# Three expert tiles laid into attention's last step, and thirteen low weight parts in one row

## What was changed

The early table counts 12 batches, not 11. Its count is copied in step 15 and its small VectorE operations stand between the parts of step 16 and not in a row at the end of step 15. The loop makes no low weight parts any more: the parts 3 to 15 are made in a row at the end of step 16 (before: 5 in the loop, 4 in step 16, 4 in step 17). Step 18, which holds only the routing of batch 15, is dropped from TensorE, ScalarE and VectorE, and its pieces stand between the first three tiles of the expert phase. The activation written ahead to bring in Gelu's table is dropped, and batch 15's Exp now stands between two Gelus.

```diff
-EARLY, EARLY_BATCHES = 12, 11
+EARLY, EARLY_BATCHES = 12, 12
-        def attention_steps(eng, step, lead, lag):
+        def attention_steps(eng, step, lead, lag, left=0):
...
-            for c in range(first + AU * turns, B + lag):
+            for c in range(first + AU * turns, B + lag - left):
                 step(0, c)
...
-        LOW_STEPS = {2: (0,), 3: (1,), 4: (2,), B: (8, 9, 10, 11), B + 1: (12, 13, 14, 15)}
+        LOW_STEPS = {2: (0,), 3: (1,), 4: (2,), B: range(3, 2 * E)}
...
-                if not isinstance(i, int):
+                if isinstance(i, int) and c == EARLY_BATCHES:
                     mm = nc.tensor.matmul(ps_early, ones_b, seen[:, par, 0, :], start=True, stop=True)
...
-            attention_steps(pe, step, 0, 3)
-            pe.wait_ge(seen_next_ok, B)
-            nc.tensor.matmul(ps_cnt, ones_b, seen[:, B % 2, 0, :], start=True, stop=True).then_inc(cnt_mm, 1)
+            attention_steps(pe, step, 0, 3, 1)
...
             pe.wait_ge(early, EARLY_STEPS)
-            expert_steps(pe, estep, lambda part, i: experts(pe, part, i))
+            head = experts(pe, "head", 0)
+            estep(0, 0, head)
+            estep(0, 1, head)
+            transpose_xn2(0, B - 1)
+            logits(0, B - 1)
+            estep(0, 2, head)
+            positions(0, B - 1)
+            pe.wait_ge(seen_next_ok, B)
+            nc.tensor.matmul(ps_cnt, ones_b, seen[:, B % 2, 0, :], start=True, stop=True).then_inc(cnt_mm, 1)
+            expert_steps(pe, estep, lambda part, i: experts(pe, part, i), 3, head)
...
+            early_behind = {residual: early_tiles_of_expert, ln2_stats: early_tiles_up_to, top_experts: early_table_ends,
+                            one_hot: early_table_past, row_max: early_table_experts, rows_low: early_table_done,
+                            weight_first: early_table_tiles, slot_by_expert: early_table_rows}
...
-                if isinstance(i, int) and c == B - 1:
-                    early_counts()
...
+                    if isinstance(i, int) and c == EARLY_BATCHES + 3 and part == slot_by_expert:
+                        early_counts()
+                    if isinstance(i, int) and c == EARLY_BATCHES + 4 and part in early_behind:
+                        early_behind[part]()
...
-                    if c == B - 1:
-                        early_table_ends()
-                        early_table_tiles()
-                        early_table_rows()
...
-                elif c % 2 == 1:
-                    weights_low(i + LOOP_WEIGHTS)
...
-            expert_steps(dve, estep)
+            estep(0, 0, None)
+            at_end = [part for part, ahead in parts if ahead == -3]
+            routed = at_end.index(rows_low) + 1
+            for part in at_end[:routed]:
+                part(0, B - 1)
+            estep(0, 1, None)
+            for part in at_end[routed:]:
+                part(0, B - 1)
+            dve.wait_ge(cnt_mm, 1)
+            nc.vector.tensor_tensor(tail_i[:], ps_cnt[0:1, :], cf_sb[0:1, CF_BASE:CF_BASE + E], ALU.add).then_inc(tab, 1)
+            nc.vector.tensor_scalar(cnt_i[:], ps_cnt, float(TR - 1), None, ALU.add).then_inc(tab, 1)
+            table_part(0)
+            table_part(1)
+            expert_steps(dve, estep, begun=2)
...
-            attention_steps(act, step, 0, 3)
-            nc.scalar.activation(eg[:, 0, 0:1], eg[:, 0, 0:1], ACT.Gelu)
+            attention_steps(act, step, 0, 3, 1)
...
             act.wait_ge(early, EARLY_STEPS)
-            expert_steps(act, estep, lambda part, i: experts(act, part, i))
+            head = experts(act, "head", 0)
+            estep(0, 0, head)
+            normalize2(0, B - 1)
+            copy_x2T(0, B - 1)
+            estep(0, 1, head)
+            rows_high(0, B - 1)
+            gap_exp(0, B - 1)
+            rows_first_expert(0, B - 1)
+            expert_steps(act, estep, lambda part, i: experts(act, part, i), 2, head)
```

More of the change, by code:

```diff
@@ L358, in attention_steps, with expert_steps @@
                     step(i, c)
-            for c in range(first + AU * turns, B + lag):
+            for c in range(first + AU * turns, B + lag - left):
                 step(0, c)
         EU = EXPERT_UNROLL
-        def expert_steps(eng, step, prepare=lambda part, i: None):
-            got = prepare("head", 0)
-            for c in range(-2, EXPERT_HEAD):
+        def expert_steps(eng, step, prepare=lambda part, i: None, begun=0, got=None):
+            for c in range(begun, EXPERT_HEAD):
                 step(0, c, got)
@@ L986, in early_counts, with early_tiles_of_expert @@
                 nc.vector.tensor_copy(early_i[:], ps_early).then_inc(early, 1)
-            def early_table_ends():
+            def early_tiles_of_expert():
                 dve.wait_ge(early, 1)
@@ L991, in early_table_ends, with early_tiles_up_to @@
                                         ALU.logical_shift_right).then_inc(early, 1)
+            def early_tiles_up_to():
                 dve.wait_ge(early, 2)
@@ L995, in early_table_ends, with early_table_past @@
                                         ALU.mult).then_inc(early, 1)
+            def early_table_ends():
                 dve.wait_ge(early, 3)
                 nc.vector.tensor_reduce(early_ends[:], early_upto[:], AX.X, ALU.add).then_inc(early, 1)
-            def early_table_tiles():
+            def early_table_past():
                 tiles = cf_sb[:, CF_TILE:CF_TILE + EARLY]
@@ L1005, in early_table_tiles, with early_table_experts @@
                 nc.vector.tensor_scalar(early_capped[:], early_ends[:], float(EARLY), None, ALU.min).then_inc(early, 1)
+            def early_table_experts():
                 dve.wait_ge(early, 6)
@@ L1012, in early_table_tiles, with early_table_done @@
                                                in1=early_capped[:], op0=ALU.min, op1=ALU.subtract).then_inc(early, 1)
-            def early_table_rows():
+            def early_table_done():
                 dve.wait_ge(early, 9)
@@ L1018, in early_table_rows, with early_table_tiles @@
                 nc.vector.tensor_copy(head_experts[:], tile_expert[0:1, 0:EARLY]).then_inc(early, 1)
+            def early_table_tiles():
                 dve.wait_ge(early, 11)
@@ L1021, in early_table_rows @@
                                         ALU.subtract).then_inc(early, 1)
+            def early_table_rows():
                 dve.wait_ge(early, 14)
@@ L1077, in _ @@
             ln1_shifts(2)
[L1078 to L1084, removed]
+            attention_steps(dve, step, 0, 3, 1)
             ex, span = tile_expert[0:1, :], EXPERT_TURNS * EU
@@ L1200, in estep @@
                     split_hidden(i, c)
-                if isinstance(i, int):
+                if isinstance(i, int) and c >= 2:
                     table_part(c)
                     due_part(c)
-            expert_steps(dve, estep)
+            estep(0, 0, None)
[12 more added lines that the diff above has]
+            expert_steps(dve, estep, begun=2)
             def piece(t, g):
```

## What the kernel has to compute

```python
B, T, C, E, H, K = 16, 256, 128, 8, 512, 2
Q, K_ = rope(ln(x) @ Wq + bq), rope(ln(x) @ Wk + bk)
V = ln(x) @ Wv + bv
A = softmax(causal(Q @ K_.T / sqrt(C)))
x = x + A @ V @ Wo + bo
logits = ln(x) @ Wr                 # [T, 8]
w, ind = top_k(logits, 2); w = softmax(w)
for e in range(8):                  # each expert on all tokens, weighted by ce (0 if not chosen)
    out += ce[:, None] * (gelu(ln(x) @ W1[e] + b1[e]) @ W2[e] + b2[e])
x = x + out
```

## Baseline

| what | value |
|---|---|
| time, median of 3 | 273.62 us (271.68 to 273.75) |
| profiled execution, its time / its span | 271.33 us / 269.4 us |
| TensorE busy | 215.7 us (80%) |
| VectorE busy | 231.0 us (86%) |
| ScalarE busy | 172.0 us (64%) |
| GpSimd busy | 173.7 us (64%) |
| mean granted TensorE clock | 0.934 |
| TensorE busy in 125 to 130 us / 130 to 135 us | 1.69 / 1.42 us of 5, granted clock 0.50 |
| VectorE busy in 110 to 115 us / 135 to 140 us | 5.00 / 0.04 us of 5 |
| TensorE busy in 145 to 165 us | 5.00 of each 5 us, granted clock 1.00 |

### Profiler output for the unedited kernel

The page is one execution under the profiler, slowest core; times in us unless marked ns, Lnnn a source line. Parts: engine busy times, 40 slices in busy tenths (PEclk is TensorE's granted clock), DMA queues, the critical chain, the costliest instruction groups (busy, mean ns, idle before and its releaser), DMA issues.

```text
span 269.4 us, 8376 instructions
## 1 busy us (share of the span) xinstructions
PE 215.7 (80%) x2139; PEld 186.8 (69%) x2140; DVE 231.0 (86%) x979; ACT 172.0 (64%) x521; POOL 173.7 (64%) x172
## 2 busy tenths in 40 slices
PE   7676986888989896835389999999999999999400
PEld 2464875777878775734268999898998989999300
DVE  3989999999999999898829999988787887886682
ACT  2224875787878787643546777686776676776530
POOL 7423166777777777657753777778777777776630
PEclk9979999999999999975579999999999999999965
DMA  7999801111111111125564425736343443339777
GB/s 200 320 363 298 243 23 41 43 42 42 40 40 51 40 40 45 36 54 102 93 173 105 99 70 104 110 84 112 85 105 89 86 103 79 89 90 335 238 218 223
DMA packets 50761, 32.02 MB, mean 119 GB/s; under 512 B 35401, under 2 KB 43986, under 8 KB 50610
## 3 DMA queue, kind: packets, MB, share of 16 engines
q1 hardware_dynamic: 41536, 20.04, 30.7%
q0 software_dynamic: 4544, 9.48, 11.1%
q10 hardware_dynamic: 4658, 2.23, 2.9%
HBM read 13.00 MB, written 14.70 MB: 103 GB/s over the span
## 4 chain that ended last, share of the span: by engine, by line
PE 45%; DVE 27%; issue 10%; DMA 7%; POOL 4%; ACT 4%; SPq 1%; POOLq 1%; ACTq 0%; DVEq 0%
PE bank L683 5%; PE bank L685 5%; PE bank L684 5%; PE bank L708 5%; PE bank L529 4%; PE bank L707 4%; PE bank L709 4%; DMA ybuf<-ys,dest 4%; POOL ybuf L1486 3%; DVE nmax L803 3%; DVE x_sb L818 3%; ACT hid L1383 2%; DMA x_sb<-x 2%; DVE rope_a L788 2%; DVE st L752 2%
## 5 line engine op out<-in xcount | busy, mean ns | idle before, releaser
L1486 POOL DMA_INDIRECT ybuf<-ys,dest x78 | 84.9, 1088 | 34.5 <-issue 22.6
L1453 POOL DMA_INDIRECT slots<-rows,slot x64 | 65.9, 1029 | 26.4 <-issue 17.9
L1383 ACT ACTIVATE hid<-bank,b1c 128x256 f32<-128x256 f32 x156 | 61.1, 476 | 32.0 <-PE bank L685 26.9
L708 PE MATMUL bank<-whl,hhl 128*128 x312 | 57.9, 220 | 0.0
L709 PE MATMUL bank<-whl,hhl 128*128 x312 | 57.7, 219 | 0.0
L707 PE MATMUL bank<-whl,hhl 128*128 x312 | 57.6, 220 | 0.0
L1194 DVE SCALAR_TENSOR_TENSOR hhl<-hid,hhl 128x1024 f16<-128x1024 f32 x39 | 47.8, 1226 | 1.3
L683 PE MATMUL bank<-xtT,whl 128*128 128x256 f16 x156 | 43.3, 277 | 3.7 <-ACT hid L1383 2.5
L1192 DVE TENSOR_SCALAR hhl<-hid 128x1024 f16<-128x1024 f32 x39 | 28.2, 723 | 17.8 <-ACT hid L1383 17.8
L684 PE MATMUL bank<-xtT,whl 128*128 128x256 f16 x156 | 43.2, 277 | 0.0
L685 PE MATMUL bank<-xtT,whl 128*128 128x256 f16 x156 | 43.1, 276 | 0.0
(11 more groups left out here) (168 smaller groups left out, 497.3 us busy)
## 6 DMA issues: line engine op xcount, KB each, us to landing
wf<-w SPq DMA_DIRECT2D x1, 2048.0 KB, 9.6
wf<-ybuf SPq DMA_DIRECT2D x4, 512.0 KB, 5.8
wf<-ybuf SPq DMA_DIRECT2D x8, 256.0 KB, 3.8
out<-x_sb ACTq DMA_DIRECT2D x8, 256.0 KB, 2.6
ybuf<-ys,dest POOLq DMA_INDIRECT x78
pads<-padt SPq DMA_DIRECT2D x1, 1064.0 KB, 9.7
slots<-pads SPq DMA_DIRECT2D x8, 133.0 KB, 3.1
slots<-rows,slot POOLq DMA_INDIRECT x64, 2.4
```

The costliest lines, as they stand in the source:

```text
L708: nc.tensor.matmul(ps, hh, lo, start=False, stop=False)
L1383: op = nc.scalar.activation(hid[:, c % 2, k, :], ps_h[c % 2][k], ACT.Gelu, bias=b1c[:, bass.ds(e, 1), k], scale=1.0 / (XS * WS))
L1453: nc.gpsimd.indirect_dma_start(slots, bass.IndirectOffsetOnAxis(slot[:, par, a, k:k + 1], 0), rows[:, par, a, :], None).then_inc(scat[par] ...
L1486: nc.gpsimd.indirect_dma_start(ybuf, bass.IndirectOffsetOnAxis(dest[:, c % EU, a:a + 1], 0), ys[:, c % 3, a, :], None).then_inc(st_y[c % E ...
```

## Measured

The edit cost 1.6% of the run time.

The changed kernel took 276.92 us (median of 4 runs, 276.26 to 277.25), the kernel before beside it 272.65 us (271.63 to 273.75): a ratio of 1.0156, 95% interval 1.0113 to 1.0198. It is slower by 1.6%, outside the predicted range of 267.5 to 274.5 us. Some executions of a kernel take over 1.5% more than its fastest; the ratios here leave these out, so they differ a little from the quotient of the medians. The span of the profiled execution is 274.9 us, before 269.4 us.

What follows compares the result with a forecast made beforehand. VectorE was taken as the limit from the last attention steps to the first tiles, TensorE dense after that; gains of 0.5 + 1 + 1 = 2.5 us gave 271.0 us, range 267.5 to 274.5 us.

Steps and rivals of the forecast that it cites:

- Net of this I count 1 us.: Batch 15's routing, 2.7 us on VectorE, moves into the wait for the first gelu's stage; net of new idle time, 1 us gained.
- the strongest way to the other side: First gelu, batch 15's routing, second table and loads from tile 6 come late, TensorE stalls: about 276 us; slower by over 1% 0.15.
- no net gain: Five low weight parts leave the loop, about 3.1 us, and the same 3.1 us return in the row behind step 16.
- The early table, 0.5 us: The early table's 2.04 us in a row on VectorE become some 1.5 us between other operations: about 0.5 us gained.
- the wait for the early count, up to 1 us: TensorE's transposes of step 15 no longer wait for the early count: up to 1 us of idle time goes.
- The table load behind the first tile's wait: On ScalarE, the table load of 1.28 us may come behind the wait for the first tile; two more follow around Exp.
- TensorE as the engine that carries the shift through: After the first tiles begin, TensorE is dense, so a shift of the start should carry through to the end.

## Review

### Why the prediction was wrong

**The main cause.** The change slowed the kernel from 272.65 to 276.92 us. It won 4.7 us in attention and lost 4.9 us from tile 0 to tile 3; what is left as the slowdown comes from late loads: the loads of expert tiles 6 to 11 stand in SyncE's program behind the count of all batches and eight copies that need it, and the change makes that count 10.8 us later (its first use on VectorE starts at 145.10 us, before at 134.29 us). The copies take SyncE 6.8 us to issue, tile 6's load starts at 153.8 us (before at 142.1 us) and lands 3.3 us later, and TensorE, done with tile 5's part at 154.0 us, stands 3.28 us. Its clock falls from 2.4 to 1.2 GHz, and tile 6 takes 4.38 us, not 2.76 us. From tile 5 to tile 7 that is 10.59 us (151.05 to 161.64) against 5.52 us: 5.1 us. With only the copies and these loads made late in the kernel before, the time was 277.49 us (1.0151 of the kernel before, interval 1.0065 to 1.0237), beside 277.27 us (1.0154) for the changed kernel on the same chip. With two of the loads moved ahead of the count in the changed kernel, no such wait was left and it took 273.79 us (1.0064, interval 1.0009 to 1.0119). The late loads are so shown from both sides; the row of weight parts, below, is a second cost of about the same worth, and as far as the traces go it is most of what took back attention's gain.

**The step that failed: "Net of this I count 1 us."** The forecast took batch 15's routing as 2.7 us of VectorE's work that could be laid into an idle stretch. But its last product, the count, is what SyncE waits for, and the sum had no term for SyncE. (The prediction lets VectorE's work end at 133.9 us, with the routing; in the trace the count comes behind it, at 134.29 us, and the wait for the gelu begins at 134.97 us.) Laid between tiles in engines that work in order, the routing waits at each step for a tile's part: its transposes for ScalarE's first gelu and a normalization (138.12 us), its positions for TensorE's tile 2 and the first `down` (143.89 us), and VectorE's rest of it for the second tile's split (143.69 us). Late loads from tile 6 on were named, with 276 us, as the strongest way to the other side, and this is what happened, but it was given 0.15 together with everything else that could make the kernel slower. The trace of the kernel before had the number that decides: its copies started at 135.18 us, 0.9 us after the count, and tile 6, taken up at 152.37 us, was loaded from 142.13 us on. Such a load needed 3.3 to 3.7 us to land, so by my estimate from these rows some 6.5 us of delay were free, and 11.7 us came.

**The row of weight parts, "no net gain": it was a loss.** Out of the loop the five parts gave about 0.5 us each (steps with a part 6.6 us, without 6.1 us), not the 0.62 us of their own length. In the row, they and the four parts of step 17 come ahead of batch 14's routing, and TensorE stood 7.97 us for it, before 1.62 us. At the end, four of the parts had stood where VectorE waits for batch 15 to come back from ScalarE and TensorE. With batch 15 routed before the tiles as before and only the row and the early table new, VectorE stood 2.65 us there, before 0.24 us, and the kernel took 273.54 us, 1.0047 of the kernel before (0.9997 to 1.0096). With the parts in their old places and batch 15 between the tiles it took 273.21 us (1.0024, 0.9975 to 1.0073), 1.3% less than the changed kernel. In the one trace of it, of a longer execution (275.83 us), TensorE still stood 2.5 us before tile 6, so the late loads were there too. So the row is a second cost, some 3.6 us by that ratio (an estimate: 0.0132 of 272.65 us); how much of it the late loads share with it stays open.

**The early table, 0.5 us, and the wait for the early count, up to 1 us: right, both a little too small.** The early table's row of 2.04 us went, and from the residual of batch 14 to the weight parts the step grew from 3.84 to 5.20 us: 0.68 us won. VectorE's idle time of 1.33 us before the residual of batch 13 went whole.

**The table load behind the first tile's wait: happened as feared.** ScalarE loaded it from 134.45 us on, after the matmuls; loaded early, in a kernel that also had two loads moved ahead, it shortened VectorE's wait by 1.28 us, and that kernel took 272.54 us, 0.9999 of the kernel before (0.9942 to 1.0055), not told apart from the 1.0064 without the early table load. The Trainium skill, page "ScalarE: Activation LUTs", section "What ACT_TABLE_LOAD costs", states about 1283 ns for a load, and the trace agrees: 1.28 us. The same section adds about 1380 ns of drain for each switch; this trace doesn't show it, since the activation before the second load ends at 140.83 us, the load starts at 140.85 us, and Exp at 142.14 us. For a switch here the measured 1.3 us holds.

**TensorE as the engine that carries the shift through: right.** From tile 7 on it took the changed kernel 113.26 us to the end, before 114.27 us; the gap was carried to the end but for about 1 us.

### What to carry to other kernels

Before work is moved into an idle stretch, follow what it produces: ask which queue waits for that, what else stands behind this wait in the same order, and how much time the last of it has to spare. Loads that need nothing from a late value belong ahead of the wait for it. Small work that seems to sit in the way (here four weight parts) may be what fills another engine's latency; take the gain of moving it from the step with and without it, not from its length. A table load goes ahead of the wait, by one early activation of the same function; here this took 1.28 us off the wait, though the time alone does not show it.

### What the runs showed of the hardware

- Issuing eight copies with addresses from registers kept SyncE busy for 5.97 to 6.84 us, and each tile's transpose and its small companion about 1.95 us, so that the order on the issuing engine did most to set when tile 6 came. The Trainium skill, page "DMA: Bandwidth & Descriptors", section "Issuing engines are not separate DMA queues", says that issuing on several engines saves only the time to initiate a DMA, "which is usually small relative to the DMA itself". For one DMA this case roughly agrees: one of the copies took about 0.85 us of SyncE (6.84 us for eight), and in the kernel before a median of 3.1 us from issue to landing; the transpose of tile 6 took 1.26 us to issue and 3.29 us to land. In a row they were not small: the load of tile 6 stood 6.84 us behind the issuing of the copies. Whether a second issuing engine would have helped wasn't tried.
- TensorE's clock fell from 2.4 to 1.2 GHz also while it worked: in the changed kernel, tile 2's matmuls go from 0.27 to 0.42 us at 140.15 us, 1.1 us after it had taken up work again, and at full clock it is only from about 143.5 us on. Ahead of that it had stood 1.25 and 0.46 us within 3 us, and before those it had run two tiles, at 1.2 GHz nearly to their end. In the timeline of TensorE:

```profile
138.12 0.44 PE L590 MATMUL bank<-cf_sb,xn 128*128 128x128 f32 x2 [1.25 <-ACT xn L1265]
139.03 0.61 PE L599 MATMUL bank<-wr_sb,x2T 128*128 128x8 f32 x4 [0.46 <-ACT x2T L1324]
139.49 0.27 PE L677 MATMUL bank<-xtT,whl 128*128 128x256 f16 x1
...
140.15 0.42 PE L677 MATMUL bank<-xtT,whl 128*128 128x256 f16 x1
```
